# Two groups of the output projection inside the last attention head, with the projections of the head before spread wider

## The chip, the cores and the metric

The kernel runs on all 8 cores of one Trainium2 chip. The cores share no data while they run: each takes one half of the query tiles of one of four sequences (tiles are dealt in turn, so that the causal work is nearly even), and computes the whole layer for its 1024 query tokens, with keys and values for all 2048 tokens of its sequence. The metric is the device time of the slowest core in microseconds. Matrix products run on the tensor engine (PE), evictions, softmax sums and norms on the vector engine (DVE), exponentials and casts on the scalar engine (ACT), a bias addition and converting DMAs on GpSimd (POOL), and plain DMAs are issued by SP.

## The reference

```python
# x (4, 2048, 2048); 16 heads of 128
qkv  = einsum('bsd,ed->bse', x, w_qkv) + b_qkv
attn = softmax(q @ k.T / sqrt(128) + causal)
out  = einsum('bsd,ed->bse', attn @ v, w_out) + b_out
x    = layernorm(x + out)
# FFN with weights held as integers: (w - 128) * scale, inner width 8192
h    = silu(x @ Wg.T) * (x @ Wu.T)
x    = layernorm(x + h @ Wd.T)
```

Each core gets the same weights, its own 1024 rows of `x` (`xq`, 8 tiles of 128 x 2048, f32) and the transposed sequence (`xkv`).

## The kernel before, in words

It is written engine by engine, with semaphores set by hand; the order of the text is the order of each engine's queue, and no scheduler moves anything.

**Attention.** There are 16 heads (0 to 15) with 8 query tiles each (j = 0 to 7), so 128 tiles, numbered n. Tile j sees 256(j+1) keys. PE's loop runs, for each n: the transposes of tile n (only in heads 14 and 15; in the heads before a DMA does them), up to three score matmuls of tile n+2, a group of projections for a later head, a fourth score matmul where tile n+2 has more than 1536 keys, and the value matmuls of tile n-1. A projection group is 16 matmuls of 128x512 for keys or queries (L761, L775), or 32 of 128x256 for values (L787). DVE runs in the same loop: copy the first eight transposed blocks out of PSUM (L603), move the scores of n+2 out with their row maxima (L540, L544), reciprocal of the sums of n+1 (L558), row maximum of n+2 (L552), and `normalise(n+1)` (L566), on which the transposes of n+1 wait. ACT takes exponentials (L396), the last blocks of a transposed tile (L416) and the projections' evictions. So in heads 14 and 15 each tile passes from DVE to PE and back to DVE.

**The end of the projections.** Keys and queries of head 15 and the last values have no natural place, since there is no later head: the six groups `END_K2, END_K3, END_Q1, END_V5, END_V6, END_V7` stand in head 14 at j = 0 to 5, and head 15 has none.

**Memory.** `Xbkv`, the transposed sequence, lies in arena `AXa`. `WoT`, the output weights, is written over it in two halves by POOL's DMAs (L341): the columns of half 0 as soon as the first 1024 tokens are done with, those of half 1 after the last projection (`PROJ_GROUPS`). `wst` holds the projection weights, and in the FFN the gate and up weights (`wbf`).

**Output projection.** For each of 8 token tiles t, and each half of the 2048 output columns, one group of 32 matmuls of 128x512 (L976) goes into two PSUM banks; the group's number is m = 2t + half, and its banks are those of m modulo 3. Tile t's residual `xt` (1 MB, f32) is loaded by SP, POOL adds the bias (L348), DVE adds the four banks' results to it (L642), takes statistics (L648, L650), ACT takes the square root (L482), DVE normalises (L654), ACT casts to bf16 (L486), PE transposes (L962) one tile later, DVE copies to `XNT` (L619). POOL stores the normalised tile for the second residual (L351). Three slots of `xt` lie over the score and probability buffers.

**FFN.** 64 slices of the inner width; gate and up (L988), silu, product, and after each eight slices the down projection (L1033, L1047). The first two gate and up weights are cast (L465, L629) ahead of the loop over t.

Of the kernel before, what the change touches and what calls it, by code (L numbers as in the profile page):

```python
# [8 lines left out]
F32 = mybir.dt.float32  # L9
# [71 lines left out]
def build_nc():  # L81
# [19 lines left out]
    with ExitStack() as es:  # L101
# [45 lines left out]
        xq_dma = [ent(nc.semaphore(f"xq_dma{i}")) for i in range(3)]  # L147
        xs_dma = [ent(nc.semaphore(f"xs_dma{i}")) for i in range(3)]
# [78 lines left out]
        xt = [reg(AWa, 8192 * i, 2048, F32) for i in range(3)]  # L227
# [11 lines left out]
        def _(e):  # L239
# [67 lines left out]
        def _(e):  # L307
# [38 lines left out]
            for t in range(NQT):  # L346
                e.wait_ge(xq_dma[t % 3], 16 * (t // 3 + 1))
                e.tensor_tensor(xt[t % 3], xt[t % 3], wide[:], OP.add).then_inc(bias_ok, 1)  # L348
                if t:
                    e.wait_ge(xn_ok, t)  # L350
                    e.dma_start(xn_d.ap()[t - 1], xt[(t - 1) % 3]).then_inc(xs_dma[(t - 1) % 3], 16)  # L351
            e.wait_ge(xn_ok, NQT)
            e.dma_start(xn_d.ap()[NQT - 1], xt[(NQT - 1) % 3]).then_inc(xs_dma[(NQT - 1) % 3], 16)
            e.dma_start(wide[:], bass.AP(dsc_d, 0, [[0, 128], [1, D]])).then_inc(dsc_dma, 16)
            for i in range(3):
                e.wait_ge(xs_dma[i], 16 * len(range(i, NQT, 3)))
            for t in range(NQT):
# [4 lines left out]
                e.dma_start(xt[t % 2], xn_d.ap()[t]).then_inc(xr_dma[t % 2], 16)  # L362
# [11 lines left out]
        def _(e):  # L374
# [31 lines left out]
            for h in range(NH):  # L406
                vg = h // 2 + 1
                v0 = 4 * (h % 2)
                for j in range(NQT):
# [35 lines left out]
                    elif h == END + 1:  # L445
                        if j == 0:
                            evict_k(END_K2, h + 1, 2, 6 + END_K2 % 2)
                        elif j == 1:
                            evict_k(END_K3, h + 1, 3, 6 + END_K3 % 2)
                        elif j == 2:  # L450
                            evict_q(END_Q1, h + 1, 512, 1024, 6 + END_Q1 % 2)
                        elif j == 3:
                            evict_v(END_V5, 7, 5, 6 + END_V5 % 2)
                        elif j == 4:
                            evict_v(END_V6, 7, 6, 6 + END_V6 % 2)
                        elif j == 5:
                            evict_v(END_V7, 7, 7, 6 + END_V7 % 2)

            def gate_cast(ic):
# [3 lines left out]
                else:  # L463
                    e.wait_ge(pj_mm, PROJ_GROUPS)
# [13 lines left out]
            gate_cast(0)  # L478
            gate_cast(1)
            for t in range(NQT):  # L480
                e.wait_ge(mv_ok, t + 1)
# [4 lines left out]
                e.activation(xnb[t % 2], xt[t % 3], AF.Identity).then_inc(xb_ok, 1)  # L486
# [36 lines left out]
        def _(e):  # L523
# [50 lines left out]

            def cast_x(i):
# [21 lines left out]
            for h in range(NH):  # L597
                for j in range(NQT):
# [24 lines left out]
            def up_cast(ic):  # L623
# [3 lines left out]
                else:  # L627
                    e.wait_ge(pj_mm, PROJ_GROUPS)
# [3 lines left out]
            up_cast(0)  # L632
            up_cast(1)
            for t in range(NQT):
                x = xt[t % 3]
                e.wait_ge(bias_ok, t + 1)
                for half in range(2):
                    m = 2 * t + half
                    e.wait_ge(op_mm, m + 1)
                    for b in range(2):  # L640
                        lo = half * 1024 + b * 512
                        e.tensor_tensor(x[:, lo:lo + 512], ps[2 * (m % 3) + b][:], x[:, lo:lo + 512],  # L642
                                        OP.add).then_inc(rs_ok, 1)
# [473 lines left out]
```

## Time and profile before

| | us |
|---|---|
| median of 3 runs | 2509.75 |
| lowest and highest of them | 2249.62, 2644.53 |
| profiled execution, its own time | 2253.67 |
| span of its slowest core (core 7) | 2252.1 |
| spans of the eight cores | 2242.5 to 2252.1 |
| PE busy | 2161.1 (96%) |
| DVE busy | 840.8 (37%) |
| ACT busy | 647.1 (29%) |

The profiled execution lies 4 us above the lowest of the three runs and 256 us below their median. The stages by the trace: projections and attention to 783.6 us, the stand-alone output projection to 902.5 us, the FFN and the last norm to the end. PE is busy in nearly all of it; the slice of the page that holds the last head (slice 14 of 40) is the one with the lowest PE share after the first, and has the lowest granted clock.

### The profile page before, as it was taken

Reading aid. Unit: us, or ns where it says so; the run is one execution under the profiler, and the core shown is the slowest. Engines: PE = TensorE matmul, PEld = TensorE weight load, DVE = VectorE, ACT = ScalarE, POOL = GpSimd, SP = SyncE. Lnnn points to the kernel's source line nnn. Section 1 sums busy time; section 2 is a strip of 40 time slices with the busy share of each in tenths; the row PEclk is TensorE's granted clock in tenths of the full one; section 3 lists DMA queues with packets and bytes.
Section 4 is the critical chain, followed back from the end, with each engine's and each line's share of the span. In section 5 each row is a group of like instructions: output and inputs, shape, how many; then the busy total and the mean of one; then the engine's idle time right before and its main releaser. Section 6 shows DMA issues by size and latency. Waiting matters only on the chain.

```text
span 2252.1 us, 31522 instructions; the slowest of 8 cores (2242.5 to 2252.1 us)
## 1 busy us (share of the span) xinstructions
PE 2161.1 (96%) x12016; PEld 1125.0 (50%) x12016; DVE 840.8 (37%) x1755; ACT 647.1 (29%) x732; POOL 85.1 (4%) x93
## 2 busy tenths in 40 slices
PE   5899999999999699999999999999999999999996
PEld 3566566656765444444444444444444444444442
DVE  1354455455555645214114113113123123123556
ACT  0233333333333411520420420420510411411424
POOL 0000000000001132000000000000000000000000
PEclk9899999999999799999999999999999999999998
DMA  9655546546557633310110210200200200200313
GB/s 246 156 92 98 121 74 109 86 83 99 89 95 113 138 113 131 131 57 1 59 54 1 73 40 1 85 29 1 85 29 1 84 29 6 80 29 19 132 38 150
DMA packets 175506, 171.77 MB, mean 76 GB/s; under 512 B 136960, under 2 KB 136960, under 8 KB 170112
## 3 DMA queue, kind: packets, MB, share of 16 engines
q1 hardware_dynamic: 161648, 110.51, 19.3%
q0 software_dynamic: 13712, 59.25, 12.3%
q8 instruction: 99, 1.62, 0.3%
q14 instruction: 47, 0.39, 0.1%
HBM read 153.48 MB, written 16.78 MB: 76 GB/s over the span
## 4 chain that ended last, share of the span: by engine, by line
PE 92%; DMA 3%; SPq 2%; DVE 1%; issue 1%; ACT 0%; POOL 0%; DVEq 0%; ACTq 0%; POOLq 0%
PE ps L988 39%; PE ps L1047 17%; PE ps L787 9%; PE ps L761 8%; PE ps L976 5%; PE ps L775 4%; PE ps L804 3%; PE ps L1033 2%; PE ps L824 2%; DMA AWa<-AWa 2%; SPq L245 1%; PE ps L857 1%; DMA AWa<-xkv 1%; PE ps L895 1%; DMA wst<-wqk 0%
## 5 line engine op out<-in xcount | busy, mean ns | idle before, releaser
L988 PE MATMUL ps<-AZa,wst 128*128 128x512 bf16 x4096 | 885.5, 379 | 3.0 <-DVE AZa L619 3.0
L988 PEld LDWEIGHTS ps<-AZa,wst 128*128 128x128 bf16 x4096 | 400.6, 98 | 486.2 <-issue 3.3
L1047 PE MATMUL ps<-AZa,AWa 128*128 128x512 bf16 x1792 | 388.1, 379 | 0.0
L667 DVE SCALAR_TENSOR_TENSOR AWa<-ps,usc_s,gsb 128x512 bf16<-128x512 f32 x128 | 90.2, 746 | 699.8 <-PE ps L988 699.8
L494 ACT ACTIVATE gsb<-ps,gsc_s 128x512 f32<-128x512 f32 x128 | 80.9, 683 | 933.4 <-PE ps L988 933.4
L1047 PEld LDWEIGHTS ps<-AZa,AWa 128*128 128x128 bf16 x1792 | 175.3, 98 | 211.5
L787 PE MATMUL ps<-wst,AXa 128*128 128x256 bf16 x1792 | 204.8, 273 | 0.0
L692 DVE TENSOR_TENSOR AXa<-ps,AXa 128x512 f32<-128x512 f32 x192 | 130.5, 690 | 189.5 <-PE ps L1047 167.2
L787 PEld LDWEIGHTS ps<-wst,AXa 128*128 128x128 bf16 x1792 | 175.3, 98 | 26.4
L540 DVE TENSOR_SCALAR_CACHE_REDUCE AWa<-ps 128x512 f32<-128x512 f32 x192 | 124.7, 687 | 113.7 <-PE ps L804 113.7
L396 ACT ACTIVATE AWa<-AWa,negm 128x256 f32<-128x256 f32 (+7 forms) x128 | 159.5, 1246 | 17.6 <-DVE negm L552 17.6
L465 ACT ACTIVATE wst<-stg,c 128x2048 bf16<-128x2048 uint8 x64 | 127.8, 1998 | 1.1 <-DMA stg<-wgu 1.1
L474 ACT ACTIVATE AZa<-stg,c 128x2048 bf16<-128x2048 uint8 x64 | 124.3, 1995 | 0.0
L775 PE MATMUL ps<-AXa,wst 128*128 128x512 bf16 x480 | 111.4, 386 | 7.6 <-DMA wst<-wqk 7.6
L761 PE MATMUL ps<-AXa,AZa 128*128 128x512 bf16 x512 | 118.4, 385 | 0.2 <-ACT AZa L389 0.2
L566 DVE TENSOR_SCALAR AWa<-AWa,rvec 128x256 bf16<-128x256 f32 (+7 forms) x128 | 105.2, 822 | 23.9 <-DMA AWa<-AWa 20.5
L976 PE MATMUL ps<-AXa,AZa 128*128 128x512 bf16 x512 | 111.6, 379 | 1.3 <-DVE AZa L572 1.3
L544 DVE CUSTOM_DVE_ANT_0 AWa<-ps,mask_s 128x256 f32<-128x256 f32 (+1 forms) x128 | 71.1, 556 | 98.9 <-PE ps L804 98.3
L378 ACT ACTIVATE AZa<-ps,bqkv_s 128x512 bf16<-128x512 f32 x64 | 44.0, 687 | 201.0 <-PE ps L761 167.8
L761 PE MATMUL ps<-AXa,wst 128*128 128x512 bf16 x448 | 101.3, 379 | 0.0
L824 PE MATMUL ps<-AWa,AZa 128*128 128x128 bf16 x1152 | 88.1, 223 | 11.9 <-DMA AWa<-AWa 11.4
L824 PEld LDWEIGHTS ps<-AWa,AZa 128*128 128x128 bf16 x1152 | 76.9, 100 | 34.0 <-issue 16.4
(84 smaller groups left out, 1145.7 us busy)
## 6 DMA issues: line engine op xcount, KB each, us to landing
stg<-wgu SPq DMA_DIRECT2D x64, 512.0 KB, 3.5
stg<-wd SPq DMA_DIRECT2D x64, 256.0 KB, 2.7
wst<-wqk POOLq DMA_DIRECT2D x24, 512.0 KB, 6.2
AWa<-xkv SPq DMA_DIRECT2D x8, 1024.0 KB, 17.7
wst<-wv POOLq DMA_DIRECT2D x8, 1024.0 KB, 10.3
AZa<-xkv SPq DMA_DIRECT2D x8, 1024.0 KB, 17.9
AXa<-wout POOLq DMA_DIRECT2D x16, 512.0 KB, 17.0
AWa<-xq SPq DMA_DIRECT2D x8, 1024.0 KB, 5.1
```

The lines of the kernel that those rows point to most:

```text
L396: e.activation(S32[s][:, 0:L], S32[s][:, 0:L], AF.Exp, bias=negm[:, s:s + 1], accum_out=sums[:, s:s + 1]).then_inc(ex_ok, 1)
L465: e.activation(wbf[2 * (ic % 2)], stg4[ic % 2][:, 0:2048], AF.Identity, bias=c128[:]).then_inc(g_cast, 1)
L474: e.activation(WD[:, (ic % 8) * 2048:(ic % 8 + 1) * 2048], stg[ic % 2][:], AF.Identity, bias=c128[:]).then_inc(wd_cast, 1)
L540: e.tensor_scalar(dst, ps[(c - 1) % 3][:, 0:nn], 0.0, -3.0e38, OP.add, OP.max, accum_out=mx4[:, 4 * s + kc:4 * s + kc + 1]).then_inc(s_cp, 1)
L692: e.tensor_tensor(acc, ps[4 * (t % 2) + b][:], acc, OP.add).then_inc(acc_ok, 1)
L761: m = e.matmul(ps[6 + n % 2][:], WK2[h % 2][:, dc * 128:(dc + 1) * 128], Xbkv[:, dc * 2048 + c * 512: dc * 2048 + c * 512 + 512], start=(d ...
L775: m = e.matmul(ps[6 + n % 2][:, 0:(b - a) * 128], WQ[:, dc * 128:(dc + 1) * 128], own, start=(dc == 0), stop=(dc == NDC - 1))
L787: m = e.matmul(ps[6 + n % 2][:, t * 256:(t + 1) * 256], Xbkv[:, dc * 2048 + (2 * c + t) * 128: dc * 2048 + (2 * c + t) * 128 + 128], WV[:, ...
L824: a = e.matmul(ps[5][:, (j % 4) * 128:(j % 4) * 128 + 128], V2[(h // 2) % 2][:, m * 256 + (h % 2) * 128: m * 256 + (h % 2) * 128 + 128], P ...
L976: r = e.matmul(ps[2 * (m % 3) + b][:], Oattn[:, ac * 1024 + t * 128: ac * 1024 + t * 128 + 128], WoT[:, ac * 2048 + half * 1024 + b * 512: ...
L988: r = e.matmul(ps[bank + th][:], wbf[w][:, dc * 128:(dc + 1) * 128], XNT[:, dc * 1024 + th * 512: dc * 1024 + th * 512 + 512], start=(dc = ...
L1047: r = e.matmul(ps[bank][:], HB[:, kk * 1024 + t * 128: kk * 1024 + t * 128 + 128], WD[:, kk * 2048 + b * 512: kk * 2048 + b * 512 + 512], ...
```

## The change

- In head 14 the groups stand at j = 0 (K2), 1 (V5), 2 (V6), 4 (V7) and 6 (K3); `END_Q1` stands in head 15 at j = 0. `PROJ_GROUPS`, on which half 1 of the output weights waits, becomes `END_Q1 + 1`.
- Two of the 16 groups of the output projection are computed in head 15: the first columns' half of token tile 0 (m = 0, banks 6 and 7) and of token tile 1 (m = 1, banks 0 and 1). Fifteen heads' part of m = 0's first bank at j = 1, of its second at j = 3, the last head's part at j = 5, m = 1's banks at j = 6 and 7. The list `OUT` gives the order of all groups: (0,0), (1,0), (0,1), (1,1), then as before.
- DVE adds them to the residual inside the attention loop (`add_x(0)` at n = 126, `add_x(1)` after it).
- The residuals of tiles 0 and 1 go to `wst` and are loaded when `END_V7` and `END_Q1` are computed. The other six use three slots as before. The first two gate and up casts, which write `wst`, come after tile 2 and tile 3 of the loop over t, and wait for the stores of tiles 0 and 1.

```diff
-END_K2, END_K3, END_Q1, END_V5, END_V6, END_V7 = range(FIRST_GROUPS + HEAD_GROUPS * (END + 1),
+END_K2, END_V5, END_V6, END_V7, END_K3, END_Q1 = range(FIRST_GROUPS + HEAD_GROUPS * (END + 1),
-PROJ_GROUPS = END_V7 + 1
+PROJ_GROUPS = END_Q1 + 1
+OUT = [(0, 0), (1, 0), (0, 1), (1, 1)] + [(t, half) for t in range(2, NQT) for half in range(2)]
+def out_bank(m):
+    return 6 if m == 0 else 2 * ((m - 1) % 3)
+def x_slot(t):
+    return t if t < 2 else 2 + (t - 2) % 3
...
-        xt = [reg(AWa, 8192 * i, 2048, F32) for i in range(3)]
+        xt = ([wst[:, 4096 * i:4096 * (i + 1)].bitcast(F32) for i in (1, 0)]
+              + [reg(AWa, 8192 * i, 2048, F32) for i in range(3)])
...
-                if t < 2:
+                if t == 0:
+                    e.wait_ge(pj_mm, END_V7 + 1)
+                elif t == 1:
+                    e.wait_ge(pj_mm, END_Q1 + 1)
+                elif t < 4:
                     e.wait_ge(pn_ok, NH * NQT)
...
-                    e.wait_ge(pj_mm, PROJ_GROUPS)
+                    e.wait_ge(xs_dma[1 - ic], 16)
+                    e.wait_ge(xb_ok, 2 - ic)
...
+            def add_x(m):
+                t, half = OUT[m]
+                x = xt[x_slot(t)]
+                e.wait_ge(bias_ok, t + 1)
+                e.wait_ge(op_mm, m + 1)
+                for b in range(2):
+                    lo = half * 1024 + b * 512
+                    e.tensor_tensor(x[:, lo:lo + 512], ps[out_bank(m) + b][:], x[:, lo:lo + 512],
+                                    OP.add).then_inc(rs_ok, 1)
...
+                    if n == NH * NQT - 2:
+                        add_x(0)
+            add_x(1)
             evict_o(2 * NH - 1)
...
+                if t == 4:
+                    up_cast(0)
+                    up_cast(1)
+                if t >= 2:
+                    add_x(2 * t)
+                add_x(2 * t + 1 if t else 2)
                 if t:
                     copy_xt(t - 1)
...
+            def out_proj(m, acs, bs):
+                t, half = OUT[m]
+                if m >= 4:
+                    e.wait_ge(rs_ok, 2 * (m - 3) + 2)
+                for ac in acs:
+                    if m in (0, 2) and ac % 2 == 0:
+                        e.wait_ge(wo_dma[8 * half + ac // 2], 16)
+                    if ac == 0 and m < 2:
+                        e.wait_ge(pj_ev if m == 0 else s_cp, PROJ_GROUPS if m == 0 else S_PER_HEAD * NH)
...
+                    elif j == 0:
+                        proj_q(END_Q1, h, 4, 8)
+                    elif j == 1:
+                        out_proj(0, range(NH - 1), [0])
+                    elif j == 3:
+                        out_proj(0, range(NH - 1), [1])
+                    elif j == 5:
+                        e.wait_ge(o_cp, 2 * NH - 1)
+                        out_proj(0, [NH - 1], [0, 1])
+                    elif j > 5:
+                        out_proj(1, range(NH), [j - 6])
...
+            e.wait_ge(pta_cp, NH * NQT - DMA_T)
+            out_proj(2, range(NH), range(2))
+            e.wait_ge(ptb_cp, (NH * NQT - DMA_T) // 2)
+            e.wait_ge(o_cp, 2 * NH)
+            for t in range(1, NQT):
+                if t >= 2:
+                    out_proj(2 * t, range(NH), range(2))
+                out_proj(2 * t + 1, range(NH), range(2))
+                transpose_xn(t - 1)
```

PE's queue at the start of head 15 (tiles j = 0 and 1), before. `ps<-ident,AWa` are the transposes, `ps<-AZa` the scores, `ps<-AWa,AZa` the values:

```order
L895 MATMUL ps<-ident,AWa 128x128 x2
L804 MATMUL ps<-AZa 128x512
L804 MATMUL ps<-AZa 128x256
L824 MATMUL ps<-AWa,AZa 128x128 x16
L895 MATMUL ps<-ident,AWa 128x128 x4
L804 MATMUL ps<-AZa 128x512 x2
L824 MATMUL ps<-AWa,AZa 128x128 x2
```

The same place in the changed kernel:

```order
L951 MATMUL ps<-ident,AWa 128x128 x2
L842 MATMUL ps<-AZa 128x512
L842 MATMUL ps<-AZa 128x256
L813 MATMUL ps<-AXa,wst 128x512 x16
L862 MATMUL ps<-AWa,AZa 128x128 x16
L951 MATMUL ps<-ident,AWa 128x128 x4
L842 MATMUL ps<-AZa 128x512 x2
L880 MATMUL ps<-AXa,AZa 128x512 x15
L862 MATMUL ps<-AWa,AZa 128x128 x2
```

The last query group (L813) and fifteen matmuls of the output projection (L880) now stand between the scores and the values.

PE's queue where attention ends and the stand-alone projection starts, before:

```order
L895 MATMUL ps<-ident,AWa 128x128 x16
L824 MATMUL ps<-AWa,AZa 128x128 x30
L976 MATMUL ps<-AXa,AZa 128x512 x128
L962 MATMUL ps<-ident,AWa 128x128 x16
L976 MATMUL ps<-AXa,AZa 128x512 x64
```

And in the changed kernel:

```order
L951 MATMUL ps<-ident,AWa 128x128 x16
L880 MATMUL ps<-AXa,AZa 128x512 x16
L862 MATMUL ps<-AWa,AZa 128x128 x30
L880 MATMUL ps<-AXa,AZa 128x512 x64
L1023 MATMUL ps<-ident,AWa 128x128 x16
L880 MATMUL ps<-AXa,AZa 128x512 x64
```

Four groups (128 matmuls) stood ahead of the first transposes of a normalised tile; now there are two. Only one of these two comes after the group that completes tile 0.

DVE's queue at the end of attention in the changed kernel. The copy to `AWa` is that of the transposed tile, `wst<-ps,wst` are the additions to the residual; before there was no addition between the copies:

```order
L593 TENSOR_SCALAR AWa<-AWa,rvec 128x2048
L610 TENSOR_TENSOR wst<-ps,wst 128x512 x2
L641 COPY AWa<-ps 128x1024
L610 TENSOR_TENSOR wst<-ps,wst 128x512 x2
L599 TENSOR_SCALAR AZa<-ps,bqkv_s 128x512
L610 TENSOR_TENSOR wst<-ps,wst 128x512 x2
L686 BN_STATS bst<-wst 128x6 x4
```

The additions of m = 0 stand behind the last `normalise`, and those of m = 1 ahead of the last eviction of attention's output.

## Rows read from the trace of the kernel before

**Rows 1.** The page: span, and busy time of PE.

```profile
span 2252.1 us, 31522 instructions; the slowest of 8 cores (2242.5 to 2252.1 us)
...
PE 2161.1 (96%) x12016; PEld 1125.0 (50%) x12016; DVE 840.8 (37%) x1755; ACT 647.1 (29%) x732; POOL 85.1 (4%) x93
```

**Rows 2.** Windows: head 14, head 15, stand-alone output projection; the header names the columns.

```profile
core 7: us, PE busy (x) PEld busy (x) DVE busy (x) ACT busy (x) POOL busy (x), PEclk, DMA share, GB/s
...
706.79:747.88 41.09, 34.82 (x312) 25.42 (x310) 25.87 (x74) 17.41 (x28) 12.69 (x16) 0.96 0.85 130
747.88:783.64 35.76, 21.91 (x178) 15.38 (x179) 25.04 (x68) 15.05 (x20) 0.00 (x0) 0.67 0.64 128
783.64:902.51 118.87, 116.92 (x624) 56.36 (x625) 60.03 (x98) 17.98 (x16) 41.15 (x15) 1.00 0.34 130
```

**Rows 3.** Timeline of PE, head 14: start, length, instruction, [idle before, releaser].

```profile
720.35 0.61 PE L895 MATMUL ps<-ident,AWa 128*128 128x128 bf16 x8
...
725.27 0.72 PE L895 MATMUL ps<-ident,AWa 128*128 128x128 bf16 x10
...
732.41 0.83 PE L895 MATMUL ps<-ident,AWa 128*128 128x128 bf16 x12 [1.72 <-DVE AWa L566]
...
740.26 1.63 PE L895 MATMUL ps<-ident,AWa 128*128 128x128 bf16 x14 [2.10 <-DVE AWa L566]
...
744.59 1.05 PE L895 MATMUL ps<-ident,AWa 128*128 128x128 bf16 x16 [1.21 <-DVE AWa L566]
```

**Rows 4.** Timeline of PE, head 15: transposes of tiles j = 1 to 7.

```profile
750.74 0.38 PE L895 MATMUL ps<-ident,AWa 128*128 128x128 bf16 x4 [0.98 <-DVE AWa L566]
...
753.95 0.80 PE L895 MATMUL ps<-ident,AWa 128*128 128x128 bf16 x6 [2.19 <-DVE AWa L566]
...
758.19 1.01 PE L895 MATMUL ps<-ident,AWa 128*128 128x128 bf16 x8 [1.95 <-DVE AWa L566]
...
763.28 1.23 PE L895 MATMUL ps<-ident,AWa 128*128 128x128 bf16 x10 [2.16 <-DVE AWa L566]
...
768.91 1.44 PE L895 MATMUL ps<-ident,AWa 128*128 128x128 bf16 x12 [1.78 <-DVE AWa L566]
...
775.15 1.65 PE L895 MATMUL ps<-ident,AWa 128*128 128x128 bf16 x14 [1.76 <-DVE AWa L566]
...
778.94 1.05 PE L895 MATMUL ps<-ident,AWa 128*128 128x128 bf16 x16 [0.91 <-DVE AWa L566]
```

**Rows 5.** Timeline of DVE: copies behind eight transposes, at full and at half clock.

```profile
733.12 0.69 DVE L603 COPY AWa<-ps 128x1024 bf16<-128x1024 bf16 x1 [0.41 <-PE ps L895]
...
764.40 0.69 DVE L603 COPY AWa<-ps 128x1024 bf16<-128x1024 bf16 x1 [1.48 <-PE ps L895]
```

**Rows 6.** Chain that ended last, in order of time: start, length, what.

```profile
707.39 3.45 PE ps L761 x16
...
783.64 27.79 PE ps L976 x128
...
811.43 0.89 PE ps L962 x16
```

**Rows 7.** Timeline, all engines: tile 0's way from its last group to its cast.

```profile
797.73 1.29 DVE L642 TENSOR_TENSOR AWa<-ps,AWa 128x512 f32<-128x512 f32 x2 [5.62 <-PE ps L976]
...
801.84 1.28 ACT L482 ACT_TABLE_LOAD   x1 [16.94 <-DVE mv L650]
...
805.24 1.91 ACT L486 ACTIVATE AWa<-AWa 128x2048 bf16<-128x2048 f32 x1 [1.81 <-DVE AWa L654]
```

**Rows 8.** POOL's bias additions (all eight: min/median/max ns), the first one's start, and DVE beside it.

```profile
L348 POOL TENSOR_TENSOR AWa<-AWa,wide x8: 4502/4526/5482, 784.3 to 878.8; 128x2048 f32<-128x2048 f32 x8
...
783.09 2.35 DVE L629 TENSOR_SCALAR wst<-stg 128x2048 bf16<-128x2048 uint8 x2
...
784.33 5.48 POOL L348 TENSOR_TENSOR AWa<-AWa,wide 128x2048 f32<-128x2048 f32 x1 [39.30 <-DMA AWa<-xq]
```

**Rows 9.** Half 1 of the output weights: its issues on POOL, and the window in which its transfer ends.

```profile
737.93 7.10 POOL L341 DMA_DIRECT2D AXa<-wout  x8 [25.56 <-PE ps L787]
...
764.00:766.00 2.00, 1.88 (x9) 0.71 (x8) 1.60 (x4) 0.38 (x1) 0.00 (x0) 0.50 0.59 110
```

More of the change, by code:

```diff
@@ L146, in build_nc @@
         wo_dma = [ent(nc.semaphore(f"wo_dma{i}")) for i in range(16)]
-        xq_dma = [ent(nc.semaphore(f"xq_dma{i}")) for i in range(3)]
-        xs_dma = [ent(nc.semaphore(f"xs_dma{i}")) for i in range(3)]
+        xq_dma = [ent(nc.semaphore(f"xq_dma{i}")) for i in range(5)]
+        xs_dma = [ent(nc.semaphore(f"xs_dma{i}")) for i in range(5)]
         xr_dma = [ent(nc.semaphore(f"xr_dma{i}")) for i in range(2)]
@@ L346, in _ @@
             for t in range(NQT):
[L347 to L348 removed]
+                x = xt[x_slot(t)]
+                e.wait_ge(xq_dma[x_slot(t)], 16 * x_turn(t))
+                e.tensor_tensor(x, x, wide[:], OP.add).then_inc(bias_ok, 1)
                 if t:
                     e.wait_ge(xn_ok, t)
[L351 removed]
+                    e.dma_start(xn_d.ap()[t - 1], xt[x_slot(t - 1)]).then_inc(xs_dma[x_slot(t - 1)], 16)
             e.wait_ge(xn_ok, NQT)
[L353 removed]
+            e.dma_start(xn_d.ap()[NQT - 1], xt[x_slot(NQT - 1)]).then_inc(xs_dma[x_slot(NQT - 1)], 16)
             e.dma_start(wide[:], bass.AP(dsc_d, 0, [[0, 128], [1, D]])).then_inc(dsc_dma, 16)
[L355 to L356 removed]
+            for t in range(NQT - 3, NQT):
+                e.wait_ge(xs_dma[x_slot(t)], 16 * x_turn(t))
+            for i in range(2):
+                e.wait_ge(xs_dma[i], 16)
             for t in range(NQT):
@@ L627, in up_cast @@
                 else:
-                    e.wait_ge(pj_mm, PROJ_GROUPS)
+                    e.wait_ge(xs_dma[1 - ic], 16)
+                    e.wait_ge(xb_ok, 2 - ic)
                 e.tensor_scalar_add(wbf[2 * (ic % 2) + 1], stg4[ic % 2][:, 2048:4096],
                                     -128.0).then_inc(u_cast, 1)
-            up_cast(0)
-            up_cast(1)
             for t in range(NQT):
[L635 to L643, printed above, removed]
+                x = xt[x_slot(t)]
+                if t == 4:
[4 more added lines that the diff above has]
+                add_x(2 * t + 1 if t else 2)
                 if t:
@@ L680, in _ @@
                     e.wait_ge(zm_ok, k + 1)
-                    e.tensor_tensor(acc, acc, xt[k % 2], OP.add).then_inc(z_ok, 1)
+                    e.tensor_tensor(acc, acc, xt[2 + k % 2], OP.add).then_inc(z_ok, 1)
                 if k == 7 and e8 < 7:
@@ L829, in values @@
                         a.then_inc(av_mm, 1)
+            def out_proj(m, acs, bs):
[7 more added lines that the diff above has]
+                        e.wait_ge(pj_ev if m == 0 else s_cp, PROJ_GROUPS if m == 0 else S_PER_HEAD * NH)
+                    for b in bs:
+                        r = e.matmul(ps[out_bank(m) + b][:],
+                                     Oattn[:, ac * 1024 + t * 128: ac * 1024 + t * 128 + 128],
+                                     WoT[:, ac * 2048 + half * 1024 + b * 512: ac * 2048 + half * 1024 + b * 512 + 512],
+                                     start=(ac == 0), stop=(ac == NH - 1))
+                        if ac == NH - 1 and b == 1:
+                            r.then_inc(op_mm, 1)
             for tc in range(4):
@@ L965, in transpose_xn @@
                             r.then_inc(tr_mm, 1)
-            for t in range(NQT):
-                for half in range(2):
-                    m = 2 * t + half
-                    if m >= 3:
-                        e.wait_ge(rs_ok, 2 * (m - 3) + 2)
-                    for ac in range(NH):
-                        if t == 0 and ac % 2 == 0:
-                            e.wait_ge(wo_dma[8 * half + ac // 2], 16)
-                        for b in range(2):
-                            r = e.matmul(ps[2 * (m % 3) + b][:],
-                                         Oattn[:, ac * 1024 + t * 128: ac * 1024 + t * 128 + 128],
-                                         WoT[:, ac * 2048 + half * 1024 + b * 512: ac * 2048 + half * 1024 + b * 512 + 512],
-                                         start=(ac == 0), stop=(ac == NH - 1))
-                            if ac == NH - 1 and b == 1:
-                                r.then_inc(op_mm, 1)
-                if t:
-                    transpose_xn(t - 1)
+            e.wait_ge(pta_cp, NH * NQT - DMA_T)
[7 more added lines that the diff above has]
+                transpose_xn(t - 1)
             def proj_gu(ic, w, bank, ths, sem):
```

55 lines of the change are left out of this document (27 added, 28 removed).

## The prediction, on record before the result

> **What bounds the kernel now.** I read the page first: PE is busy 2161.1 of 2252.1 us [rows 1], so a change can only pay where PE is idle or slow. The windows by stage come second [rows 2]: head 14 holds 6.3 us of PE idleness in 41.1 us, head 15 holds 13.9 us in 35.8 us and ran at a granted clock of 0.67, partly at the lower of its two levels (1.2 instead of 2.4 GHz), while the stand-alone output projection is nearly full at clock 1.00. Third, PE's timeline there: in head 15 every tile's transposes wait 0.9 to 2.2 us for DVE's `normalise` [rows 4]. Head 15 is thus a loop DVE, PE, DVE; PE has no projection to do meanwhile. In head 14 the same wait appears only from j = 5 on [rows 3]. PE, outside its queue's order, has room for work here; the change brings some.
>
> **Prices.** A 128x512 matmul in a dense row starts every 0.216 us (16 in 3.45), a 128x128 transpose every 0.056 (16 in 0.89) [rows 6]; I use the same 0.056 for a value matmul, which has the same shape, and 0.11 for a 256-wide score. A group of 32 matmuls of 128x512 is 27.79 / 4 = 6.95 us [rows 6]. I first cost everything at full clock and with no collision, then add what these may cost.
>
> **1. The stand-alone projection** loses groups m = 0 and 1: 2 x 6.95 = **-13.9 us**. All of it was on PE's path.
>
> **2. The first transposes of a normalised tile come too early.** In the stage before, tile 0's last group ended about 0.2 us ahead of DVE's addition at 797.73, and its cast ended at 805.24 + 1.91 = 807.15 [rows 7]: 9.6 us, with a table load of 1.28 inside. PE had two groups (13.9 us) to do meanwhile. Now tile 0 is complete only after m = 2, and just m = 3 (6.95 us) covers the chain before PE must transpose it. ACT's table load comes at the same place. **+2.7 us**. Behind it, tile 1 is covered by two groups again.
>
> **3. Head 14, tile by tile** (start of the transposes to the next start). j = 0 to 2 keep one group each: no change up to 720.35 [rows 3], though two are now value groups. j = 3 loses its group and becomes a DVE-bound tile. What such a tile takes is read from head 15, j = 3: 763.28 - 758.19 = 5.09 at half clock [rows 4]; at full clock the copy behind eight transposes starts 0.71 after they start (733.12 - 732.41) instead of 1.12 (764.40 - 763.28) [rows 3 to 5], so 4.7, where 4.92 stood. j = 4 has V7 instead of V6: 7.14 as before, since its fourth score still stands behind the group. j = 5 loses its group: 6.24 at half clock (775.15 - 768.91) [rows 4], so 5.6 at most, against 7.85. j = 6 gets K3: on PE 14 transposes 0.8, a score 0.1, 3.45, 12 values 0.7 = 5.0, against 4.33. j = 7 starts with `normalise` long done: 3.1, against 3.29. Sum of j = 3 to 7: 25.6 against 27.53 (720.35 to 747.88): **-2.0 us**.
>
> **4. Head 15, tile by tile.** j = 0 with Q1: 0.1 + 0.3 + 3.45 + 0.9 = 4.8. j = 1: 4 transposes 0.2, two scores 0.4, 15 matmuls 3.25, 2 values 0.1 = 4.0. j = 2: 4.24 [rows 4], a little less at full clock: 4.1. j = 3: PE's work is 0.45 + 0.65 + 3.25 + 0.35 = 4.7, the same as DVE's 4.7. j = 4: 5.63 - 0.4 = 5.2; j = 5: 6.24 - 0.4 = 5.8, its two matmuls (0.4) lie in the wait of 1.76; the eviction it waits for, of the value tile before, is done by then. j = 6: 0.8 + 3.45 + 0.7 = 4.95. j = 7: 0.9 + 3.45 + 14 and 16 values 1.7 = 6.05, after which m = 2 starts at once, since it needs neither the last eviction nor its bank. Sum 39.6 against 35.76 [rows 2]: **+3.8 us**. Here is where the moved 13.9 us of matmuls are paid in part.
>
> Together: -13.9 + 2.7 - 2.0 + 3.8 = **-9.4 us**.
>
> **5. The clock.** In head 14, after waits of 1.72 and 2.10 us, PE's 14 transposes took 1.63 instead of 0.8 [rows 3]. The changed kernel has tiles without a group at j = 3, 5, 7 of head 14 and j = 2, 4, 5 of head 15, with PE waiting some 3 us in each longer one, and a dense piece after each. In head 15 before, half clock cost only about 0.4 per tile, because DVE set the pace; for a dense piece of 3.45 us it costs up to another 3.45. Bounds: 0, if no piece starts low; 17 us, if V7, K3, the second fifteen and m = 1 (3.45 + 3.45 + 3.25 + 6.9) all run low from end to end. I take 2.5, as in the row of 14 transposes: the clock is low for a part of a piece, two or three times.
>
> **6. POOL beside DVE.** The bias additions of tiles 0 and 1 (4.5 us each [rows 8]) move from the stand-alone stage, where DVE had nothing of the kind to do, into head 15: POOL issues half 1 of the weights when Q1 is done (about 750), which takes 7.1 us [rows 9], then adds from about 757 to 766. `normalise`, in the loop that sets the pace, falls due every 4 to 5 us. What happens when both want SBUF shows once: DVE's cast was under way to 783.09 + 2.35 = 785.44, POOL's addition began at 784.33 and took 5.48 instead of 4.50, so it lost about what was left of the cast [rows 8]. The case the other way round, POOL first, the trace doesn't have. Bounds: 0 (DVE passes) and 9.0 (two whole additions). I take 3: one addition is met by chance in its middle (2.3), and the second, which starts just after a `normalise`, is nearly over when the next is due.
>
> By the Trainium skill ("SBUF — State Buffer", section "Who interferes with whom") DVE and GpSimd share a pair of ports under an exclusive lock, and a tensor_scalar from SBUF to SBUF that comes second is blocked until the first instruction ends. The row of 5.48 us agrees for POOL coming second.
>
> **What I cost at nothing, and its cover.** The half 1 weights: issued at 737.93 before, ended near 765.2 [rows 9], 27.3 us; now from 750, plus some 3 us for tile 1's residual beside it, to about 780, and m = 2 starts near 785. Cover gone, the weights' last eighths would still be read up to 6 us later than the first. `add_x(0)` (1.3 us) lies behind the last `normalise`, while PE does m = 1; `add_x(1)` beside the 1.7 us of values. SP's two residual loads stand behind the last DMA transpose. The two gate and two up casts (2.35 us on DVE [rows 8]) go where DVE is busy 60 of 119 us [rows 2], and their weights are wanted only when the stage ends. The first write of the FFN's products now waits for the last tile's store, which is issued right behind that tile's norm, a whole gate and up group ahead.
>
> **Sum.** -9.4 + 2.5 + 3.0 = -3.9: 2253.7 - 3.9 = **2249.8 us** for an execution like the profiled one. That one stands 4 us above the lowest of the three runs shown, and far below their median of 2509.75; the spread of 395 us among those has nothing to do with a step above, and the number I give is for the profiled kind.
>
> **Rivals.**
> - *All hidden* (0.20): the clock holds, since the filled tiles lie between the empty ones, and POOL never meets `normalise`. 2253.7 - 9.4 = 2244.3. For it: PE's share in heads 14 and 15 rises from about 0.74 to near 0.9. Against it: the low clock after only 2.1 us of waiting.
> - *POOL holds DVE twice* (0.15): each addition starts right after DVE's copy and delays a `normalise` for almost all of its 4.5 us; nothing on PE covers tile j = 2 and j = 4, which have no matmuls of the projection. 2253.7 - 9.4 + 9.0 + 2.5 = 2255.8. The Trainium skill's lock, named above, would make this possible; how often depends on the moment at which the half 1 issues end.
> - *The clock falls before each dense piece* (0.12), the case on the other side: all four pieces named in 5 run at 1.2 GHz from end to end. It decides from 6.4 us of such loss on. 2253.7 - 9.4 + 3.0 + 17 = 2264.3. Against it: in head 14 the clock was back within 4 us of the transposes at 740.26, as those of 744.59 took 1.05 [rows 3]. The Trainium skill ("TensorE: Matmul & The Clock Gate", "HAM oscillation — how this bites in real kernels") tells of a kernel in which every dense piece starts cold after its wait.
> - *The weights come late* (0.08): if the transfer of half 1 takes 35 us from 750 instead of 30, m = 2 waits at its start, 1 to 4 us: 2252.
> - *It doesn't do what it says*: PE stands at j = 1 for Q1's eviction, which is queued on ACT behind an exponential; at worst 1 us, and within the numbers above.
>
> **Chances and range.** Forecast 0.45 (2247 to 2252); the rivals as given. The range reaches from all hidden, less the 4 us by which the lowest run lies under the profiled one, to the double collision, with a part of the clock case: 2240 to 2259; outside it lies about 0.1 on the clock's side and a little below. What a measurement of this kernel can tell from no change is 2%, 45 us, and no case reaches it: within 2% 0.96, faster 0.02, slower 0.02.
>
> **What would show it.** Right: the stand-alone stage near 108 us instead of 118.9, head 15 from 39 to 45 us, head 14 near 39, a wait of nearly 3 us ahead of the first transposes of a normalised tile, POOL's additions beside a DVE gap of 1 to 4 us. Wrong: head 15 over 48 us, matmuls of a dense piece 0.43 us apart, or a DMA as what PE waits for ahead of m = 2.

## The result, and the profile of the changed kernel

The changed kernel is **slower by 0.46%**: ratio of its times to those of the kernel before 1.0046, 95% interval 1.0031 to 1.0060; medians 2263.5 and 2252.1 us over 12 executions each. Some executions of either kernel are disturbed (up to 2682 us, whatever the kernel) and are left out of the ratio. The forecast was 2249.8, range 2240 to 2259: the median lies 4.5 us above the range, and the sign is wrong.

The page of the changed kernel:

```profile
span 2262.9 us, 31327 instructions; the slowest of 8 cores (2246.5 to 2262.9 us)
...
PE 2151.8 (95%) x11797; PEld 1124.2 (50%) x12016; DVE 852.7 (38%) x1755; ACT 647.4 (29%) x732; POOL 83.0 (4%) x93
```

The span is 10.8 us longer than in [rows 1]. PE's busy time, 9 us less, says little: the page has 11797 matmuls beside 12016 weight loads, so 219 records are missing from it. DVE's busy time has grown by 12 us with the same 1755 instructions. The windows by stage (head 14, head 15, stand-alone projection, rest; columns as in [rows 2], but core 2, the slowest here, where the rows of before are core 7's):

```profile
707.19:750.74 43.55, 34.06 (x291) 24.56 (x294) 25.84 (x74) 16.83 (x27) 5.59 (x8) 0.88 0.68 122
750.74:802.23 51.49, 35.73 (x254) 21.07 (x259) 33.77 (x70) 13.10 (x19) 14.83 (x10) 0.83 0.74 163
802.23:912.11 109.88, 104.38 (x553) 50.44 (x561) 63.21 (x95) 20.50 (x17) 31.35 (x13) 0.98 0.28 106
912.11:2262.00 1349.89, 1322.50 (x6037) 602.41 (x6160) 403.82 (x567) 356.95 (x288) 9.55 (x18) 0.99 0.15 50
```

The stand-alone stage gave back 9.0 us against [rows 2], head 14 took 2.5 more and head 15 15.7 more. DVE in head 15 is busy 33.8 us instead of 25.0. PE's timeline, the transposes and what followed them:

```profile
725.52 1.23 PE L951 MATMUL ps<-ident,AWa 128*128 128x128 bf16 x10 [3.10 <-DVE AWa L593]
...
734.02 0.83 PE L951 MATMUL ps<-ident,AWa 128*128 128x128 bf16 x12 [1.72 <-DVE AWa L593]
...
739.59 1.65 PE L951 MATMUL ps<-ident,AWa 128*128 128x128 bf16 x14 [2.10 <-DVE AWa L593]
...
741.25 5.69 PE L799 MATMUL ps<-AXa,AZa 128*128 128x512 bf16 x16
...
747.45 1.06 PE L951 MATMUL ps<-ident,AWa 128*128 128x128 bf16 x16
...
759.65 0.50 PE L951 MATMUL ps<-ident,AWa 128*128 128x128 bf16 x6
...
771.11 1.01 PE L951 MATMUL ps<-ident,AWa 128*128 128x128 bf16 x8 [10.19 <-DVE AWa L593]
...
773.19 4.87 PE L880 MATMUL ps<-AXa,AZa 128*128 128x512 bf16 x14
...
819.18 1.05 PE L1023 MATMUL ps<-ident,AWa 128*128 128x128 bf16 x16 [2.97 <-ACT AWa L513]
```

Two things stand out. **One wait of 10.19 us**, where [rows 4] has 1.95, ahead of tile j = 3's transposes in head 15; all eight cores have it, 10.19 or 10.20 us long. And **dense pieces (8 or more large matmuls in a row) partly at half clock**: K3's 16 matmuls take 5.69 us instead of 3.6, fourteen of the second fifteen of m = 0 4.87 instead of 3.2, each behind a wait. Over these two pieces alone the granted clock was 0.63 and 0.70, over the first bank of m = 1 0.76, over V7 0.93, and over the second bank of m = 1 1.00. The windows around them show the granted clock (PEclk, the third column from the right):

```profile
739.00:747.00 8.00, 7.41 (x36) 3.94 (x36) 2.82 (x7) 2.13 (x3) 0.00 (x0) 0.60 0.00 1
762.00:771.00 9.00, 0.00 (x0) 0.00 (x0) 8.82 (x7) 1.46 (x2) 8.29 (x2) 0.72 1.05 149
771.00:775.00 4.00, 3.89 (x16) 1.97 (x17) 2.75 (x10) 0.00 (x0) 0.00 (x0) 0.50 1.03 158
```

What DVE and POOL did ahead of and during the long wait, from their timelines:

```profile
761.34 0.68 DVE L567 TENSOR_SCALAR_CACHE_REDUCE AWa<-ps 128x512 f32<-128x512 f32 x1
...
762.48 0.16 DVE L579 TENSOR_REDUCE negm<-mx 128x1 f32<-128x3 f32 x1
762.58 8.27 DVE L593 TENSOR_SCALAR AWa<-AWa,rvec 128x1024 bf16<-128x1024 f32 x1
...
761.31 8.98 POOL L371 TENSOR_TENSOR wst<-wst,wide 128x2048 f32<-128x2048 f32 x2
```

The same `normalise` in the kernel before:

```profile
757.18 0.75 DVE L566 TENSOR_SCALAR AWa<-AWa,rvec 128x1024 bf16<-128x1024 f32 x1
```

It took 0.75 us there and 8.27 here, and the longer one behind it, of 1280 elements, takes 0.89 here. It was due 1.3 us after POOL's additions began and ended at 770.85, 0.56 after they ended (770.29). The two additions stand back to back, and DVE didn't get in between. DVE's instructions just ahead of it, also beside POOL's first addition, kept their lengths: 0.68 us for one that reads PSUM, 0.16 for one of three SBUF elements. So what was held is the long instruction from SBUF to SBUF.

### The profile page after: what moved, and what is told of

Read it like the earlier page. It is cut to its first block, busy times and chain, and to the rows that moved or that the text cites. A ratio compares the mean times of both kernels' runs of the same rounds, so it can differ in the third digit from the quotient of the medians.

```text
span 2262.9 us, 31327 instructions; the slowest of 8 cores (2246.5 to 2262.9 us)
## 1 busy us (share of the span) xinstructions
PE 2151.8 (95%) x11797; PEld 1124.2 (50%) x12016; DVE 852.7 (38%) x1755; ACT 647.4 (29%) x732; POOL 83.0 (4%) x93
## 4 chain that ended last, share of the span: by engine, by line
PE 90%; DMA 4%; SPq 2%; DVE 2%; issue 1%; ACT 0%; POOL 0%; DVEq 0%; another core or an unknown queue 0%; ACTq 0%; POOLq 0%
PE ps L1042 39%; PE ps L1101 17%; PE ps L825 9%; PE ps L799 9%; PE ps L880 5%; PE ps L813 4%; PE ps L862 3%; PE ps L1087 2%; DMA AWa<-AWa 2%; PE ps L842 2%; SPq L263 2%; DMA AZa<-xkv 1%; DVE AWa L593 1%; PE ps L951 1%; DMA wst<-wqk 0%
## 5 line engine op out<-in xcount | busy, mean ns | idle before, releaser
L593 DVE TENSOR_SCALAR AWa<-AWa,rvec 128x256 bf16<-128x256 f32 (+7 forms) x128 | 112.7, 881 | 25.2 <-DMA AWa<-AWa 21.9
L799 PE MATMUL ps<-AXa,AZa 128*128 128x512 bf16 x502 | 120.1, 391 | 1.2 <-ACT AZa L408 0.4
L813 PE MATMUL ps<-AXa,wst 128*128 128x512 bf16 x480 | 111.3, 386 | 7.0 <-DMA wst<-wqk 7.0
L880 PE MATMUL ps<-AXa,AZa 128*128 128x512 bf16 x499 | 115.6, 390 | 0.9 <-issue 0.2
```

The source lines that it names most:

```text
L593: e.tensor_scalar_mul(Pb2[s][:, 0:L], S32[s][:, 0:L], rvec[:, s:s + 1]).then_inc(pn_ok, 1)
L799: m = e.matmul(ps[6 + n % 2][:], WK2[h % 2][:, dc * 128:(dc + 1) * 128], Xbkv[:, dc * 2048 + c * 512: dc * 2048 + c * 512 + 512], start=(d ...
L813: m = e.matmul(ps[6 + n % 2][:, 0:(b - a) * 128], WQ[:, dc * 128:(dc + 1) * 128], own, start=(dc == 0), stop=(dc == NDC - 1))
L880: r = e.matmul(ps[out_bank(m) + b][:], Oattn[:, ac * 1024 + t * 128: ac * 1024 + t * 128 + 128], WoT[:, ac * 2048 + half * 1024 + b * 512: ...
```

## The experiments

**Two theories** came out of this. A: POOL's additions hold `normalise`, and with it the loop DVE, PE, DVE; its rival B: something else that happens then, as the transfers of the weights' second half and of tile 1, holds it. C: the pieces that are spread wider leave whole tiles empty, the clock falls in them, and the next dense piece pays; its rival (D in the last runs): PE's waits are enough for that anyhow, filled or not.

One table for all: mean over the eight cores of each profiled execution, us; heads counted from one tile's first transpose to the next. "Total" is the three stages; j is the tile whose period is meant. The part ahead of head 14, the same in all kernels, took 698.0 to 701.7 us in the mean in these executions, so for differences of a few us the total tells more than the whole time. Each row is one profiled execution; six kernels (no bias, in pieces, gap, projection only, spreading only, filler) have no ratio beside it. Where the clock was low the cores of one execution differ (head 14 of late bias 40.9 to 44.0 us); in every kernel with groups of the output projection in the head, j = 2 of head 15 is within 0.02 us on all eight.

| kernel | head 14 | its j = 4 | j = 6 | head 15 | its j = 2 | j = 3 | stand-alone | total |
|---|---|---|---|---|---|---|---|---|
| before | 41.3 | 7.1 | 3.8 | 35.6 | 4.1 | 5.1 | 118.9 | 195.8 |
| changed | 42.6 | 8.3 | 7.1 | 50.7 | 11.5 | 6.8 | 109.3 | 202.6 |
| late bias | 42.9 | 8.6 | 7.0 | 42.3 | 3.9 | 5.5 | 109.5 | 194.7 |
| no bias | 42.6 | 8.4 | 7.0 | 42.0 | 3.9 | 5.3 | 109.5 | 194.0 |
| bias in pieces | 42.8 | 8.7 | 6.9 | 50.7 | 11.3 | 6.8 | 109.1 | 202.5 |
| gap | 42.2 | 8.4 | 6.6 | 46.6 | 7.0 | 6.8 | 109.9 | 198.7 |
| projection only | 47.6 | 7.2 | 3.6 | 41.3 | 3.9 | 6.3 | 109.3 | 198.2 |
| spreading only | 42.6 | 8.3 | 7.0 | 38.2 | 4.0 | 5.1 | 118.9 | 199.8 |
| filler (late bias) | 40.9 | 7.3 | 6.1 | 41.3 | 3.9 | 5.1 | 108.8 | 191.1 |
| even (late bias) | 34.8 | 5.4 | 3.9 | 38.2 | 3.9 | 4.7 | 109.4 | 182.5 |
| even, late transposes | 34.8 | 5.4 | 3.9 | 37.9 | 3.9 | 4.7 | 105.1 | 177.8 |

### Late bias

```diff
 # POOL, for t in range(NQT)
+                if t == 0:
+                    e.wait_ge(pn_ok, NH * NQT)
                 e.tensor_tensor(x, x, wide[:], OP.add).then_inc(bias_ok, 1)
 # DVE
-                    if n == NH * NQT - 2:
-                        add_x(0)
-            add_x(1)
+            add_x(0)
             evict_o(2 * NH - 1)
+            add_x(1)
```

> The changed kernel, but POOL waits for the last normalise before the bias additions of tiles 0 and 1, and DVE adds m = 0 and m = 1 after its last copy. Theory A (POOL's two additions, one right behind the other, held the normalise of tile j = 3 of head 15, 8.27 us instead of 0.75): the wait of 10.2 us ahead of that tile's transposes falls to about 2 to 3, and the low clock behind it with it; 7.4 to 10 us less than the changed kernel, 2253 to 2256, ratio to before 1.000 to 1.002. Rival B (the normalise was held by something else that happens then: the weights' and tile 1's transfers, or writing them down on POOL): the 10.2 us stay, ratio 1.004 to 1.005.

Measured: ratio to before 0.9988, interval 0.9955 to 1.0020; the wait ahead of tile j = 3's transposes is down to 2.67 us. The median, 2252.0 us, lies a little under the 2253 to 2256 expected.

```profile
756.75 0.61 PE L952 MATMUL ps<-ident,AWa 128*128 128x128 bf16 x8 [2.67 <-DVE AWa L595]
...
776.28 8.98 POOL L373 TENSOR_TENSOR wst<-wst,wide 128x2048 f32<-128x2048 f32 x2 [21.81 <-DVE AWa L595]
```

The same 8.98 us of POOL's work now lie behind the last `normalise` (776.28) and hold none; j = 2 is back at 3.9 us. Total 7.9 us under the changed kernel. A holds; B falls as far as the transfers go, which stayed where they were. DVE's additions moved too in this kernel, so the next run keeps every place. The interval takes in 1, so this kernel isn't shown to be faster than the one before.

### No bias

```diff
-                e.tensor_tensor(x, x, wide[:], OP.add).then_inc(bias_ok, 1)
+                w = 1 if t < 2 else D
+                e.tensor_tensor(x[:, 0:w], x[:, 0:w], wide[:, 0:w], OP.add).then_inc(bias_ok, 1)
```

> The changed kernel in its order, with the bias added to only one of the 2048 columns of tiles 0 and 1 (the rest of that addition is left out). Theory A: the normalise of tile j = 3 of head 15 takes 0.75 us again and the wait ahead of its transposes is 2 to 3 us; head 15 about 42 instead of 51.5 us. Rival B: 8.27 us as before, head 15 at 51.

Head 15 took 42.0 us and its j = 2 3.9, as A has it. With every order and wait of the changed kernel kept, it is the additions' length alone that makes the hold. Late bias (42.3) has got back all of it.

### Bias in pieces

```diff
+                w = 256 if t < 2 else D
+                for lo in range(0, D, w):
+                    r = e.tensor_tensor(x[:, lo:lo + w], x[:, lo:lo + w], wide[:, lo:lo + w], OP.add)
+                    if lo + w == D:
+                        r.then_inc(bias_ok, 1)
```

> The changed kernel with the bias additions of tiles 0 and 1 cut into eight pieces of 256 columns each. If DVE waits for the end of the POOL instruction under way, and gets its turn then (A), the normalise of tile j = 3 takes 0.75 plus at most one piece, 0.6 us; head 15 about 42 to 43 us. If POOL keeps its turn over instructions that follow each other without a gap (A2, as the 8.27 us over both additions suggest: 761.31 + 8.98 = 770.29, and normalise ended at 770.85), the normalise still takes about 8 us and head 15 stays at 51.

```profile
766.64 8.16 DVE L597 TENSOR_SCALAR AWa<-AWa,rvec 128x1024 bf16<-128x1024 f32 x1
...
765.36 11.38 POOL L373 TENSOR_TENSOR wst<-wst,wide 128x256 f32<-128x256 f32 x16
...
774.21 1.16 POOL L373 TENSOR_TENSOR wst<-wst,wide 128x256 f32<-128x256 f32 x1
```

Cutting helped nothing: head 15 stays at 50.7. A piece of POOL's starts every 0.68 us, so twelve began while `normalise` was held; it ended at 774.80, which by its own 0.75 us puts its turn near 774.1, and the piece beside it took 1.16 us instead of 0.7. So the hold isn't the rest of one instruction; it lasts over instructions that follow each other at once. Here it ended while POOL still had that piece and two more to do. Why it ended there, and whether a limit in time or in number stands behind it, stays open.

### Gap

```diff
+                if t == 1:
+                    e.wait_ge(pn_ok, (NH - 1) * NQT + 4)
                 e.tensor_tensor(x, x, wide[:], OP.add).then_inc(bias_ok, 1)
```

> The changed kernel, but POOL's second bias addition (tile 1) waits until the normalise of tile j = 3 of head 15 is done. Each normalise can then meet one addition only. If the hold is the rest of the POOL instruction under way, plus a next one that follows without a gap, that normalise is held until the end of the first addition (about 3.7 instead of 7.5 us) and the one of j = 4, due 3.8 us after the second addition starts, by under 1 us: period of j = 2 about 7.7 instead of 11.46, head 15 about 47 us. If the hold doesn't depend on the second addition's place, head 15 stays at 51.

```profile
757.46 3.83 DVE L595 TENSOR_SCALAR AWa<-AWa,rvec 128x1024 bf16<-128x1024 f32 x1
765.38 1.24 DVE L595 TENSOR_SCALAR AWa<-AWa,rvec 128x1280 bf16<-128x1280 f32 x1
...
756.18 4.54 POOL L373 TENSOR_TENSOR wst<-wst,wide 128x2048 f32<-128x2048 f32 x1
761.43 4.51 POOL L373 TENSOR_TENSOR wst<-wst,wide 128x2048 f32<-128x2048 f32 x1 [0.70 <-DVE AWa L595]
```

One pause on POOL is enough: `normalise` ends at 761.29, again 0.57 after the first addition's end (760.72), and the next, which meets the last 0.56 us of the second addition, takes 1.24 instead of 0.89. j = 2 took 7.0 us, less than the 7.7 expected; head 15 46.6 against 47. What fits the changed kernel, this one and the next: a `normalise` that falls due while POOL adds ends 0.2 to 0.6 us after POOL pauses. The run in pieces is the exception: there it ended before POOL did.

The Trainium skill ("SBUF — State Buffer", "Who interferes with whom") has the pair of ports locked for one instruction. The gap run agrees with that; by the pieces, whose ends didn't let DVE in, the hold is longer than one instruction, and here the measurement decides.

### The projection in the head only

The change, with the six groups back at their old places in head 14 (the order in `END_...` and the branches on j as in the kernel before).

> The changed kernel with the six projection groups back in their old places (K2, K3, Q1, V5, V6, V7 at j = 0 to 5 of head 14, none in head 15); output projection in the head, residuals and early bias as in the change. Half 1 of the weights is then issued at the end of j = 5 of head 14 and POOL's two additions follow 7 us later, some 38 us after head 14's start, for 9 us. Theory A: the collision moves with them. The normalise of head 15's first tile, due 40.5 us after head 14's start, is held to the additions' end at about 47, so j = 7 of head 14 takes about 10 instead of 3.3 to 4.5 us, and j = 2 of head 15 takes 3.9 instead of 11.46. Rival: the hold belongs to head 15's own work at j = 2 and stays there.

```profile
744.99 8.98 POOL L371 TENSOR_TENSOR wst<-wst,wide 128x2048 f32<-128x2048 f32 x2
...
746.48 7.66 DVE L593 TENSOR_SCALAR AWa<-AWa,rvec 128x256 bf16<-128x256 f32 x1
...
754.39 0.37 PE L951 MATMUL ps<-ident,AWa 128*128 128x128 bf16 x2 [8.54 <-DVE AWa L593]
```

The collision moved with POOL's additions to j = 7 of head 14, which took 10.6 us on every core, and j = 2 of head 15 took 3.9. The `normalise` held is one of 0.35 us by itself. The place of the hold is set by when the last projection is done, its size by what is left of the additions. The rival falls.

The total is 198.2, 2.4 us over the kernel before, with a hold of 6.5 us in it (10.6 against 4.1 at j = 7). So the projection in the head, without the spreading and with the additions late, would be near 191.7, by an estimate from these rows; that kernel was not run.

### Spreading only

The kernel before, with the projections moved as in the change, and nothing else.

> The kernel before with only the projections moved as in the change (K2, V5, V6, V7, K3 at j = 0, 1, 2, 4, 6 of head 14, Q1 at j = 0 of head 15); no output projection in the head, residuals and casts as before. By the tiles of the changed kernel: head 14 takes 42 to 43.6 us as there (the clock low at j = 4 and j = 6), 1 to 2 us more than before, and head 15 some 37.5 us (2 more at j = 0, less at the full-clock tiles). So the spreading alone costs 2 to 4 us, ratio about 1.001 to 1.002. Rival: the prediction's step, head 14 at 39.1 us, ratio at or under 1.000.

```profile
705.96:749.40 43.44, 34.30 (x296) 24.47 (x294) 25.83 (x74) 16.84 (x27) 5.58 (x8) 0.88 0.59 98
749.40:786.80 37.40, 23.31 (x194) 15.72 (x195) 24.92 (x68) 15.59 (x21) 5.85 (x8) 0.77 0.80 151
```

Total 199.8 against 195.8: this part of the change costs 4.0 us by itself, where step 3 and the j = 0 of step 4 had it nearly free. With the 2.4 of the run before it makes 6.4 of the 6.8 us that the changed kernel lost. Head 14's clock is 0.88 instead of 0.96 [rows 2]; its j = 6 takes 7.0 us where full clock gives 5.0 (the filler run has it). Not all of the 4.0 is the clock's: j = 0 of head 15, now with Q1, takes 2.2 us more at full clock.

### Filler

Late bias with eight superfluous matmuls in each of two empty tiles:

```diff
+                        elif j == 3:
+                            filler(END_V7, WV)
...
+                        elif j == 5:
+                            filler(END_K3, WQ)
```

> As the late-bias kernel, with 8 superfluous 128x512 matmuls (1.7 us) in each of the empty tiles j = 3 and j = 5 of head 14; their result is overwritten. Theory C (tiles 4 and 6 of head 14 took 8.50 and 7.86 instead of 7.14 and 5.0 us because the clock was low after the empty tiles): with the waits partly filled they take 7.1 and 5.0, and head 14 falls from 43.6 to about 39.5 us. Rival: the clock falls nevertheless, since the waits are still over 1 us, and head 14 stays at 43 to 44.

```profile
707.14:747.00 39.86, 33.15 (x306) 24.13 (x308) 25.75 (x74) 16.78 (x27) 5.58 (x8) 1.00 0.70 133
...
732.76 0.83 PE L959 MATMUL ps<-ident,AWa 128*128 128x128 bf16 x12 [1.87 <-DVE AWa L595]
...
738.75 0.94 PE L959 MATMUL ps<-ident,AWa 128*128 128x128 bf16 x14 [2.01 <-DVE AWa L595]
```

On this core more work made head 14 faster: clock 1.00, and 39.9 us. On three of the eight cores j = 6 fell to 5.0 us; on the five others it stayed at 6.7. The waits ahead are nearly the same on all eight, 1.7 to 1.9 and 2.0 us, so their length alone doesn't decide which cores keep the clock. Mean 40.9 against 42.9 for late bias (the six kernels with this head 14 lie between 42.2 and 42.9), where 39.5 was expected. C holds in direction; two fillers cure the piece at j = 4 (7.3) on every core, and half of the one at j = 6.

### Even, and even with late transposes

The better cure is to fill the empty tiles with the work itself. `proj_k`, `proj_q`, `proj_v` take a part of their range (PE's part of the edit; ACT's evictions and `PROJ_GROUPS` follow the new order, and the bias is late):

```diff
+                        if j < 2:
+                            proj_v(END_V5, 7, 5, [j])
+                        elif j == 2:
+                            proj_v(END_V6, 7, 6)
+                        elif j == 3:
+                            proj_v(END_V7, 7, 7)
+                        elif j == 4:
+                            proj_k(END_K2, h + 1, 2, range(8))
+                        elif j == 5:
+                            proj_q(END_Q1, h + 1, 4, 8, range(8))
+                        elif j == 6:
+                            proj_k(END_K3, h + 1, 3, range(8))
+                    elif j == 0:
+                        proj_k(END_K3, h, 3, range(8, 16))
+                    elif j == 1:
+                        out_proj(0, range(8), [0])
+                    elif j == 2:
+                        out_proj(0, range(8, NH - 1), [0])
...
                     scores(n + 2, range(3, kcs))
+                    if h == END + 1 and j == 4:
+                        proj_k(END_K2, h + 1, 2, range(8, 16))
+                    elif h == END + 1 and j == 5:
+                        proj_q(END_Q1, h + 1, 4, 8, range(8, 16))
```

> The late-bias kernel with the projections in order V5, V6, V7, K2, Q1, K3 and cut in halves, so that every tile of head 14 but the last has 8 or 16 matmuls of 128x512 (in j = 4 and 5 half of them behind the fourth score), head 15 has 8 at j = 0 and 7 or 8 at each of j = 1 to 4 from m = 0. Theory C (the clock falls where a tile leaves PE waiting 3 us, and a dense piece then pays; and a piece ahead of the fourth score holds the DVE loop): head 14 about 33.5 to 35 us instead of 43, head 15 37 to 39 instead of 42; together 12 to 14 us less than the late-bias kernel, ratio to before 0.992 to 0.994. Rival D (PE's waits of 1 to 2 us in nearly every tile are enough to drop the clock anyhow): head 14 38 or more, ratio 0.995 or more.

Measured: **ratio 0.9939**, interval 0.9915 to 0.9963. Head 14 34.8 us on every core, head 15 37.1 to 40.0. D falls, by head 15: there PE waits 1.0, 1.2, 1.4 and 1.7 us ahead of j = 2 to 5, and the transposes behind each run at full clock on all cores. (In head 14 the waits are under 1 us, and 1.24 at its end, so D isn't tried there; its clock is 1.00 in the row of head 14 below.) In head 15 j = 6 is still 4.9 on three cores and 6.2 to 7.8 us on five, behind a wait of 2.36 on all eight.

Not all of the 12.2 us under late bias is the clock's. The forecast's steps 1 to 4, all at full clock, make 186.4 us, and this kernel has 182.5. The other 3.9 us and more come from the work's new places: j = 4 of head 14 takes 5.4 us, where whole groups at full clock took 7.14. This run moves, splits and reorders at once, so the shares were not measured apart.

Then the order at the start of the stand-alone stage:

```diff
 # DVE
                     add_x(2 * t)
+                if t == 2:
+                    copy_xt(0)
                 add_x(2 * t + 1 if t else 2)
-                if t:
+                if t >= 2:
                     copy_xt(t - 1)
 # PE
                     out_proj(2 * t, range(NH), range(2))
+                if t == 2:
+                    transpose_xn(0)
                 out_proj(2 * t + 1, range(NH), range(2))
-                transpose_xn(t - 1)
+                if t >= 2:
+                    transpose_xn(t - 1)
```

> As the even kernel, with the first transposes of a normalised tile moved behind group m = 4 (and DVE's copies of them behind m = 4's addition). The wait of 2.97 us ahead of them goes, and with it the low clock that followed on some cores: the stand-alone stage 105 us instead of 108.2 or 109.9; 3 to 4.5 us less than the even kernel, ratio to before 0.990 to 0.993. Rival: tile 1's chain is then late instead, and a wait of a few us comes ahead of its transposes; no gain.

This run's profile has the stage at 105.0 or 105.1 us on all cores, as expected, and no wait ahead of any of the first seven tiles' transposes. The ratio is that of a second run of the same kernel:

> The even kernel with late transposes once more, for its ratio. By the tiles of its profile (head 14 34.9, head 15 37.1 to 38.8, stage 105.1 us, against 41.5, 35.5 and 118.9 before) it is 17 to 19 us below the kernel before: ratio 0.991 to 0.993.

```profile
701.34:736.22 34.88, 31.74 (x299) 23.46 (x301) 25.82 (x74) 16.27 (x27) 5.58 (x8) 1.00 0.95 181
736.22:774.99 38.77, 30.69 (x246) 18.26 (x251) 24.86 (x68) 13.10 (x19) 14.82 (x10) 0.96 0.88 183
774.99:880.07 105.08, 102.55 (x554) 50.13 (x562) 64.89 (x97) 20.50 (x17) 31.40 (x13) 1.00 0.29 114
```

**Ratio 0.9932**, interval 0.9909 to 0.9955, median 2233.1 us: the fastest version here, 0.7% under the kernel before. The profile's total is 18.0 us under that of before; the executions show 15 (10 to 20). Against the even kernel the gain (4.7 us by the profiles) is inside both intervals.

## Why the prediction was wrong

- **Step 1** (-13.9) and **step 2** (+2.7): right. The stage came to 109.3 us in the mean where 107.7 follows from them, with a wait of 2.97 us where step 2 said. On five cores another 1.7 us is the clock's; the remaining 0.5 is in neither step.
- **Step 3**, tile by tile: j = 3 and j = 5, 4.7 and 5.6 us, and j = 7, 3.3, came as read from the rows of head 15; so did j = 0, 1, 4, 7 of **step 4** (4.9, 4.0, 5.2, 6.0 for 4.8, 4.0, 5.2, 6.05). Reading one tile's period from another stage worked wherever the clock was that of the rows. What failed is that j = 4 and 6 of head 14 and j = 3, 5 and 6 of head 15 didn't run at full clock.
- **Step 5, the clock**: mis-sized. I took 2.5 us, "for a part of a piece, two or three times". The clean sum (186.4 us on the total of before) against late bias (194.7, no collision) makes it **8.3 us** at most, as a remainder: 3.6 in head 14, 2.9 in head 15, 1.8 in the stage (0.5 of which full-clock cores have too). In the profiled core it was more: 1.4 + 2.9 at j = 4 and 6 of head 14, 2.4 + 0.5 + 1.6 at j = 3, 5 and 6 of head 15, 2.2 in the stage, and 1.7 in the first gate and up group (8.75 us), 12.7 in all with those 0.5. The mechanism of step 5 held, the clock low for a part of a piece; its size and its count were wrong. The row of 14 transposes was the wrong measure: it is short work, of which half clock costs 0.8 us, while what followed here were pieces of 3.45 us, of which K3 took 2.1 us longer, and in this core there were seven places instead of two or three. The rival on the other side was wrong too: no piece ran at half clock from end to end, V7 had 0.93, and the second bank of m = 1 1.00.
- **Step 6, POOL beside DVE**: mis-sized. I took 3 us, one chance hit and a small one. It was **7.5 us** (11.5 against 3.9 at j = 2), and 7.9 in the total. Two errors: I treated the hit as chance, though the wait is 10.19 or 10.20 us on all eight cores, since the additions and the `normalise` both follow from Q1's place; and I let DVE in between two additions. The rival "POOL holds DVE twice" came nearer in size (9.0 us), but by two `normalise`, each held by one addition; what happened is one held by both.
- **Half 1 of the weights, the casts, the stores**: costed at nothing, rightly. m = 2 started straight behind the values.
- **The range** took the bound of one unknown with the middle of the other. Both came out above what the range allowed them together: in the profiled core -9.4 + 12.7 + 7.4 = +10.7, against a span longer by 10.8 us. That these agree so well is partly luck, since the span also holds 0.4 us ahead of head 14 and compares two different cores. By the means the total went from 195.8 to 202.6, +6.8 where -3.9 was forecast: 5.8 of these 10.7 us are step 5's (8.3 for 2.5), 4.9 step 6's (7.9 for 3).

## What to carry to other kernels

When work is put into a loop that another engine paces, write down what that engine shares with the newcomers: here 9 us of POOL's additions, nothing where they stood, cost 7.5 because they stood beside DVE's one long SBUF to SBUF instruction per tile, and nothing that shows again once they stood behind the last of these. And deal the work that fills waits evenly: the same ten pieces, whole and with tiles left empty between them, ran at half clock in part and lost up to 8 us by it; most of them halved and dealt to nearly every tile, they gave a kernel 0.6% faster than the one before, partly by the clock and partly by shorter tiles.

## What the runs showed of the hardware that I had not expected

- A DVE `normalise` that falls due beside POOL's additions doesn't get its turn at the boundary of two POOL instructions that follow each other at once: 8.27 us over two additions of 4.5, 8.16 us over twelve boundaries of 0.7 us pieces. A pause in POOL's queue lets it in (3.83 us). DVE's instructions that read PSUM kept their 0.68 us beside the same addition.
- The hold shows as the DVE instruction's own duration (0.75 became 8.27 us), not as idle time before it; the share of DVE's busy time rose with no work added. In [rows 8] the lengthened instruction was POOL's.
- Eight superfluous matmuls in each of two tiles, 3.5 us of work, shortened head 14 by 2.0 us in the mean.
- The same wait doesn't give the same clock on every core: behind 2.36 us in the even kernel three cores took 4.9 us for j = 6 of head 15 and five 6.2 to 7.8.
